# State-space stage of a two-layer block: another order of VectorE's keeps, wide products and taps within a slot

## Time and profile before

| what | value |
|---|---|
| measured, median of 3 runs | 2718.75 us |
| profiled execution, its own time | 2719.38 us |
| span of the profile | 2717.7 us |
| TensorE busy over the span | 2254.6 us (83%) |
| VectorE / GpSimd / ScalarE busy | 1565.9 / 1363.7 / 1170.2 us |
| busy in 600 to 1000 us (400 us of the stage) | TensorE 381.69, VectorE 297.46, ScalarE 279.30, GpSimd 272.43 us, granted clock 1.00 |
| one wide product, L935 | 1218 ns |
| one tap, L926 (three to a chunk) | 482 ns |
| one keep, L943 | 418 ns |
| TensorE idle before the transposes L1037, 800 to 1064 us | 11.0 us, of it 10.7 behind the keeps |
| first gate products of four slots in a row | at 903.53, 922.86, 944.20, 964.85 us |

### The profile page before, as it was taken

One profiled execution on the slowest core, in us unless ns is written; L12 is line 12 of the kernel. 1 busy time (PEld: TensorE's weight loads), 2 busy tenths in 40 slices (PEclk: granted clock), 3 DMA queues, 4 the chain that ended last, 5 costly groups with the idle time before them and its releaser, 6 DMA issues. The chain is left out here.

```text
span 2717.7 us, 39897 instructions
## 1 busy us (share of the span) xinstructions
PE 2254.6 (83%) x12164; PEld 1565.0 (58%) x12164; DVE 1565.9 (58%) x3410; ACT 1170.2 (43%) x2636; POOL 1363.7 (50%) x1300
## 2 busy tenths in 40 slices
PE   4038999999999999999999589978664779999992
PEld 2015776766766776677676378754421365666661
DVE  3767777777777767777767245538741342222223
ACT  2025666767776676667676122210120341111110
POOL 0304666667666666666666356646437003333320
PEclk9568999999999999999999899989877899999996
DMA  8532334444434444444444455547500016111115
GB/s 298 217 82 101 130 133 134 135 135 134 141 132 133 136 132 138 133 130 138 130 130 125 126 149 151 150 136 224 166 26 1 0 28 208 45 47 45 45 41 195
DMA packets 188938, 331.61 MB, mean 122 GB/s; under 512 B 52416, under 2 KB 124480, under 8 KB 188480
## 3 DMA queue, kind: packets, MB, share of 16 engines
q1 hardware_dynamic: 151984, 242.68, 28.8%
q0 software_dynamic: 22016, 54.79, 6.1%
q10 hardware_dynamic: 14736, 31.61, 3.2%
HBM read 245.02 MB, written 83.85 MB: 121 GB/s over the span
## 5 line engine op out<-in xcount | busy, mean ns | idle before, releaser
L926 DVE SCALAR_TENSOR_TENSOR m_cv<-m_hp,conv,m_cv 128x256 f32<-128x256 f32 x864 | 416.4, 482 | 280.1 <-ACT m_cv L828 261.2
L1300 PE MATMUL e_u<-wup,e_xgT 128*128 x1152 | 424.7, 502 | 7.1 <-DVE e_xgT L1258 4.1
L755 POOL TENSOR_TENSOR m_er<-m_er,m_cT 128x1024 f32<-128x1024 f32 x128 | 301.4, 2355 | 151.3 <-DVE m_ar L935 151.3
L865 ACT ACTIVATE m_ar<-m_ar,m_ta 128x128 f32<-128x128 f32 x1024 | 313.1, 388 | 113.1 <-DMA m_ar<-acum_rows_dram 112.2
L1017 PE MATMUL m_hp<-xnT,wpj 128*128 128x259 f32 x1152 | 321.6, 403 | 28.8 <-PEq L144 25.6
L1242 ACT ACTIVATE e_sil<-e_u 128x128 f32<-128x128 f32 (+1 forms) x216 | 82.9, 384 | 577.6 <-PE e_u L1300 565.6
L1300 PEld LDWEIGHTS e_u<-wup,e_xgT 128*128 128x128 f32 x1152 | 203.8, 192 | 135.6 <-issue 117.4
L1025 PE MATMUL m_gp<-xnT,wpj 128*128 128x256 f32 x1024 | 267.9, 384 | 2.8 <-ACT m_gT L846 2.6
L1017 PEld LDWEIGHTS m_hp<-xnT,wpj 128*128 128x128 f32 x1152 | 210.3, 194 | 83.4 <-issue 44.7
L1075 PE MATMUL m_out<-wo,m_gT 128*128 128x256 f32 x1024 | 248.4, 385 | 0.2 <-DVE m_gT L967 0.2
L1317 PE MATMUL e_d<-wdn,e_hidT 128*128 x864 | 223.0, 381 | 1.0 <-DVE e_y L1271 1.0
(11 more groups left out here) (244 smaller groups left out, 3973.8 us busy)
## 6 DMA issues: line engine op xcount, KB each, us to landing
m_ar<-acum_rows_dram SPq DMA_DIRECT2D x128, 512.0 KB
m_er<-eacum_rows_dram SPq DMA_DIRECT2D x128, 512.0 KB
rows_by_slot<-blank_rows ACTq DMA_DIRECT2D x1, 18576.0 KB, 76.1
e_xg<-rows_by_slot SPq DMA_DIRECT2D x144, 129.0 KB
m_xrow<-xn_rows SPq DMA_DIRECT2D x32, 512.0 KB
j_yg<-y_rows SPq DMA_DIRECT2D x32, 512.0 KB, 4.0
xn_rows<-n_xn SPq DMA_DIRECT2D x16, 512.0 KB, 8.4
wup<-in_w SPq DMA_DIRECT2D x8, 1024.0 KB
```

What stands on the lines that cost most here:

```text
L755: g.tensor_tensor(er[:, t], er[:, t], middle(cT[:, t * P:(t + 1) * P], HQ), ALU.mult).then_inc(scaled.sem, 1)
L865: ins = a(row, row, ACT.Exp, bias=ta[:, t, q * HQ + h:q * HQ + h + 1])
L926: v_.scalar_tensor_tensor(o, hp[n % 2][:, j:j + BLK], conv[:, c, j:j + 1], o, ALU.mult, ALU.add).then_inc(tapped.sem, 1)
L1300: ins = nc.tensor.matmul(u_ps[a.slot(2)][b][:, 0:width], xgT[:, a.slot(2), c, :], wup[:, c, ds(e * (2 * f) + b * width, width)], start=c = ...
```

```diff
@@ gpsimd, body(w, u, v)
                     if u:
                         i, q = u
-                        mixed.wait(pool, i, q * TB + TB)
                         scale(i, q, 0)
                         weigh(i, q, 0)
                         weigh(i, q, 1)
@@ vector, body(w, u, v)
-                    if u:
-                        mix(*u, 0)
-                        mix(*u, 1)
                     for c in range(CQ):
                         if u:
                             keep(*u, c)
-                        if soon[c] is not None:
-                            taps(w[0], soon[c])
+                        if u and c == 0:
+                            mix(*u, 0)
+                        if c and soon[c - 1] is not None:
+                            taps(w[0], soon[c - 1])
+                    if u:
+                        mix(*u, 1)
+                    if soon[-1] is not None:
+                        taps(w[0], soon[-1])
                     if w:
                         taps(w[0], late[0], (lambda: grow(*u, 0)) if u else None)
```

## The result

The kernel after takes 2825.32 us (median of 8 runs, 2821.77 to 2829.97) against 2720.59 us before: a ratio of 1.0385, 95% interval 1.0374 to 1.0397, or 104.7 us more. The prediction had the direction, but 2825 us lies far above its range of 2728 to 2770 us.

What follows compares the result with a forecast made beforehand. It took TensorE to bound the kernel, losing time only waiting for VectorE at transposes and projections. Terms 37.5 - 7.2 + 4.8 gave +35 us on 2718.75 us; it predicted 2753 us, between 2728 and 2770 us.

Steps and rivals of the forecast that it cites:

- its wait for the last keep: GpSimd's earlier start of the decay rows was claimed only to meet its wait for the last keep; no time given.
- the sum: Whole kernel: 37.5 - 7.2 + 4.8 = +35 us on 2718.75 us.
- a gap of 3.40 us: VectorE's gap, claimed to have room for the second wide product; no time of its own given.
- Slots with two early tap groups: Removed wide product (1.18 us) becomes waiting: -0.45 us in the slot that opens a block, otherwise 0 to +0.3 us.
- the way to the other side: Three other slots lose 0.6 us stalls at two transposes each, loop under 1 us: 2676 us; faster by over 0.3%: 0.09.
- a serial loop: Slot with four early tap groups: projection, transpose, keep, taps in series, 3.3 us where 2.07 us before; +2.5 us, 15 times.

## Why the prediction was wrong

**The main cause.** VectorE's wide product (two SBUF inputs, 1024 elements) and GpSimd's scale (of the decay rows) and weighing (which the state update reads) did not run at the same time: one stood still until the other was done. The wait that the change removed had kept the scale behind both wide products. Without that wait, the scale (2.36 us) runs into the first product; the second product, moved behind the last keep, runs into the weighing that the state update needs. When the wide products were replaced by reductions of one SBUF input and the same length (1208 against 1218 ns), with order and waits of the changed kernel kept, it took 2735.64 in place of 2825.32 us: some 90 of the 105 us were this lock (86 when each time is first compared with the runs of the kernel before beside it). With the reductions and the taps moved back as well, 2716.39 us is the time of the kernel before. Removing the wait alone from the old kernel took it to 2851.79 us, and the one-input reduction there brought it to 2753.49 us.

The Trainium skill says this on the page "SBUF — State Buffer", section "SBUF: two separate sides": a VectorE instruction with two SBUF inputs and a GpSimd instruction that reads SBUF share an exclusive lock, and the one that does not start first "fully blocks". By that rule, the trace of the kernel after agrees: a product issued at 916.23 under a scale that ended at 918.02 ended at 919.12, 1.10 us later, and two weighings, the first issued under a product, took 2.96 in place of 2.04 us. Who is first does not always follow from the starts in the profile (last section). The taps and keeps, which take one of their two tensors from PSUM, overlapped the same GpSimd work (251 taps and 41 keeps in the kernel after): the taps stayed at 481 ns and the keeps at 417 ns, the longest at 485 and 426.

**Step by step.**

- *GpSimd may start its scale of the decay rows earlier and then only meets its wait for the last keep; nothing stands in the sum for it.* Wrong, and the dearest miss. The wait before the scale was read as idle time of an engine off the path. It kept the scale off the wide products: with it put back for the first product alone the kernel took 2775.05 us, 46 to 50 us less.
- *The second wide product, moved behind the last keep, fits in a gap of 3.40 us that VectorE has there.* It fits there for VectorE. But that gap is when GpSimd weighs, on the way to the state update: TensorE's wait for the weighing rose from 0.6 to 62.6 us, 49 waits of 1.28 us on average. With the reductions it was 16.0 us.
- *Slots with two early tap groups change by -0.45 to +0.3 us.* Wrong by the two steps above. The 48 of them took 1001.4 us, against 961.4 before: 0.8 us more each. With the reductions they took 935.4 us, 0.5 us less each than before. So without the lock on the wide products they gain more than the sum gave them (26 us, of it 14 in the first block, in place of 2.4), by what the prediction had named as the way to the other side: the stalls at the transposes went, from 59.5 to 5.3 us of waiting behind the keeps.
- *In the slot with six projections, projection, transpose, keep and taps become a serial loop, +2.5 us in each of 15 slots, 37.5 us.* Right in mechanism and size. TensorE's waits behind the taps went from 1.4 to 65.2 us. With the reductions these 15 slots took 24.2 us on average against 21.5 before: 2.7 us more each, 40 us in all. In the changed kernel they took 26.0 us: the lock adds 1.8 us to each, and 1.4 us to each of the other 48.
- The forecast of slower was right, but for the smaller of two reasons. What it described, the new order without the lock, came to 19 us (2735.64 against 2716.5 us) where the sum had 35 us, as the other slots gained more; the 86 to 90 us of the lock stood nowhere in it.

## What to carry to other kernels

A semaphore wait between GpSimd and VectorE may guard no data and still be worth keeping: here it kept two engines from blocking each other, and its removal alone took the old kernel from 2716.5 to 2851.79 us. Before moving or freeing a VectorE instruction with two SBUF inputs, look at what GpSimd does in the new place, and cost an overlap as waiting for the other instruction's end, not as running side by side. Unchanged instructions with a longer mean (1218 to 1788 ns) and a minimum that did not move (1215 and 1207 ns) are how such a lock shows in the rows.

## What was not expected of the hardware

GpSimd's indirect DMA was held up by VectorE's gated product (two SBUF inputs), but did not itself hold VectorE up. In the kernel before:

```profile
903.90 0.69 DVE L967 TENSOR_TENSOR m_gT<-m_gT,m_y 128x512 f32<-128x512 f32 x1
904.01 1.43 POOL L796 DMA_INDIRECT rows_by_slot<-m_xrow,posi  x1 [0.30 <-issue]
904.51 2.35 DVE L935 SCALAR_TENSOR_TENSOR m_ar<-m_ar,m_gm 128x1024 f32<-128x1024 f32 x2
```

The indirect DMA, mostly 0.96 to 1.00 us elsewhere, was issued under a gated product with 0.58 us to go and took 1.43 us. That holds for all 31 that were issued under an undelayed gated product in this trace: each took what was left of the product and 0.84 us more (0.84 to 0.85). The two wide products issued during the DMA took their 2.35 us; none of the 46 wide products that were issued during an indirect DMA took over 1225 ns.

It is otherwise where a scale follows the DMA at once. With the wait removed from the old kernel, two wide products were issued at 928.41, during an indirect DMA (928.05 to 929.02) and before the scale (929.04 to 931.41). Both ended by 933.63, 2.22 us after the scale's end, so next to nothing of either was done before it; the scale was not delayed. In that trace 15 wide products issued 0.55 to 0.64 us ahead of such a scale's start were held up behind it, and all 31 issued 0.84 us or more ahead of one were not. In the kernel after, a gated product issued 0.59 us ahead took 3.52 in place of 0.69 us:

```profile
934.69 0.97 POOL L796 DMA_INDIRECT rows_by_slot<-m_xrow,posi  x1 [0.30 <-issue]
...
935.09 3.52 DVE L966 TENSOR_TENSOR m_gT<-m_gT,m_y 128x512 f32<-128x512 f32 x1
935.68 2.37 POOL L755 TENSOR_TENSOR m_er<-m_er,m_cT 128x1024 f32<-128x1024 f32 x1
```

So an instruction that starts first by the profile can still be second at the lock. Why is open; no run isolated it.

Stalls seem to have cost TensorE its clock too. In the slot with six projections of the kernel after, TensorE was busy for 1.08 of 3.00 us, and the granted clock then fell from 1.00 to 0.50 (the 1.2 GHz level), with four gate matmuls in 1.92 us that take 1.03 at 1.00. Windows view, kernel after:

```profile
980.00:983.00 3.00, 1.08 (x7) 0.62 (x5) 2.79 (x5) 1.50 (x3) 0.00 (x1) 1.00 0.25 104
983.00:985.00 2.00, 2.00 (x8) 1.62 (x9) 0.26 (x1) 0.56 (x1) 0.00 (x0) 0.67 0.25 104
985.00:987.00 2.00, 1.76 (x5) 0.95 (x4) 1.53 (x4) 0.47 (x1) 0.00 (x0) 0.50 0.20 82
```

The two kernels with the lowest clock over the stage's middle, 0.97, are the ones whose time rose by the most beyond their waits: with the wait removed from the old kernel the waits grew by 99.6 us and the time by 135.3 us, and with the taps put back in the new one by 77.5 and 102.5 us. In the kernels at 1.00 the two stay within 15 us of each other. No run changed the clock alone, so its share of the time is not shown.
